# Scatter stage of a graph kernel: earlier gathers and extra-row product on GpSimd, an earlier block sum on VectorE

## The chip, the cores and the metric

The kernel runs on one core of one Trainium2 chip. The metric is the device time of one launch in microseconds; the kernel before takes 11706.68 us, the median of three runs (11703.26 to 11707.83).

## The reference, cut to what matters

A graph has 12500 nodes with 64 features and 412500 edges (200000 random pairs in both directions, and one loop for each node), sorted by destination node `row`; `col` is the other end. Three layers of learned edge masks and one plain graph convolution follow each other:

```
for l in range(3):
    h = relu(concat(relu(x[row]@nb_W+nb_b), relu(x[col]@self_W+self_b)) @ att1_W + att1_b)
    mask = clip(sigmoid(h @ att2_W + att2_b) * 1.5 - 0.45, 0, 1)
    d = clip((segment_sum(mask, row) + 1e-6) ** -0.5, 0, 10)
    x = segment_sum(mask * d[row] * d[col] * x[col], row)     # scatter stage
    out += x
x = layernorm(x0 + out)
p = segment_sum(deg[row]**-0.5 * deg[col]**-0.5 * x[col], row)  # scatter stage
result = layernorm(x + relu(p @ weight + bias))
```

Each segment sum is one pass of the scatter stage, so the stage runs four times. The scale of the destination node is applied after the pass, that of the source node before it, and in the last pass every mask is 1.

## The kernel before, in words

The nodes are cut into 98 blocks of 128. A block of destination nodes owns 51 tiles of 128 edge slots: 49 tiles (two for 64 slots of each of the 98 source blocks, packed by halves) and 2 extra tiles for edges that did not fit. The 51 tiles form seven groups of 8, 8, 7, 7, 7, 7 and 7 tiles; group 6 has 5 ordinary tiles and the 2 extra ones. Each group has a PSUM bank of its own, and an eighth bank takes the block's sum. Selections are made by matrix products with one-hot matrices in fp8, which lie in DRAM and are loaded for each block by SyncE. The float32 node table is held as three bf16 planes whose sum is exact.

Before all this the edges are sorted, the one-hots are made, and in each layer the edge stage (lines 848 and 867) computes the masks. The scatter stage follows. For one block it does, group by group:

1. TensorE `cols` (line 848): looks the source rows up, 6 products of 128x64 for a tile, into the bank of the group.
2. VectorE `weighted` (line 1401): bank times mask, into plane 0 of the tile buffer `yrl` in float32.
3. ScalarE (line 742): casts the upper half (bf16) of plane 0 back into the bank.
4. VectorE `rest` (line 1408): plane 0 minus the bank, into plane 1. This is the remainder.
5. GpSimd `low_planes` (line 635): plane 1 minus its own upper half, into plane 2.
6. TensorE `scatter` (line 910): the three planes times the row one-hots, 128x192 for a tile, added up over all 51 tiles in the sum bank.

After the last group VectorE `sums` (line 1413) adds the three parts of the sum bank into the result. The extra tiles have no `cols`: GpSimd gathers their rows by two indirect DMAs (line 560, called by `gather_extra`; index copied by ScalarE at line 717) and multiplies them with the masks (`extra_rows`, line 623) into plane 0 of group 6. ScalarE's cast of group 6 waits for that product.

Each engine executes its queue in a written order, and semaphores tie the queues. TensorE's order for block t, with the scatters of the block before marked by a prime, is: cols 0, scatter 3', cols 1, scatter 4', scatter 5', cols 2, scatter 6', cols 3, cols 4, scatter 0, cols 5, scatter 1, cols 6, scatter 2. VectorE's is: weighted 0, weighted 1, rest 0, weighted 2, rest 1, sums of the block before, weighted 3, rest 2, and so on to rest 6. GpSimd's is: low 0, gather 0, low 1, low 2, gather 1, low 3, low 4, extra product, low 5, low 6. `sums` waits for scatter 6' (line 1412), and scatter 0 waits for `sums` (line 905), since both use the sum bank. Gather 0 waits for the last remainder of the block before and for its indices (lines 605 and 606). Rest g waits for the cast of g, low g for rest g, scatter g for low g. SyncE's loads for a block (`segment_loads`, line 467) wait for scatters and lookups of the block before.

Of the kernel before, what the change touches and what calls it, by code (L numbers as in the profile page):

```python
# [20 lines left out]
NG = 7  # L21
# [23 lines left out]
def wait_alone(eng, sem, value):  # L45

    eng.wait_ge(sem, value)
    eng.nop(nofuse=True)


def gnn_kernel(nc, x, src, dst, nb_W, nb_b, self_W, self_b, att1_W, att1_b, att2_W, att2_b,
# [8 lines left out]
    XT = XP * S // P  # L60
# [22 lines left out]
    with ExitStack() as ctx:  # L83
# [138 lines left out]
        xd_d = nc.dram_tensor("xd_table", [NP, C], F32, kind="Internal").ap()  # L222
# [106 lines left out]
        def tiles(a):  # L329
            return a.rearrange("p (t c) -> p t c", c=C)  # L330
# [32 lines left out]
        def value(eng, e):  # L363
            return e if isinstance(e, int) else eng.snap(e)

        def over_rows(eng, t0, n0, body):

            body(value(eng, t0), value(eng, n0), 0, False)
            with eng.Fori(0, NB - 1) as i:
                body(eng.snap(t0 + 1 + i), eng.snap(n0 + 1 + i), eng.snap(i + 1), True)  # L370
# [170 lines left out]
        def _(pool):  # L541
# [17 lines left out]
            def gather(to, table_d, index, done):  # L559
                nc.gpsimd.indirect_dma_start(out=to, out_offset=None, in_=table_d,  # L560
                                             in_offset=bass.IndirectOffsetOnAxis(ap=index, axis=0)).then_inc(done, 16)
# [25 lines left out]
            with pool.Fori(0, NB // 2) as i:  # L587
                for u in range(2):
                    t = pool.snap(i * 2 + u)
# [12 lines left out]
            def gather_extra(t, k, table_d):  # L602

                if k == 0:
                    wait_alone(pool, z_used, t * NG + NG)
                    wait_alone(pool, ix_ready, t + 1)
                gather(xg[:, k * C:(k + 1) * C], table_d, ixb[:, k:k + 1], xg_in)
# [9 lines left out]
            def low_planes(t0, layer):  # L617

                def extra_rows(t, m, R):

                    wait_alone(pool, xg_in, t * (16 * XT) + 16 * XT)
                    wait_alone(pool, sc_ps, m * NG + NG)
                    nc.gpsimd.tensor_tensor(tiles(yrl[:, 0, MT * C:]), tiles(xg[:]),
                                            mask_all[:, bass.ds(R * TT + MT, XT)].unsqueeze(2).to_broadcast([P, XT, C]),
                                            ALU.mult).then_inc(y_extra, 1)

                def block_of_rows(t, m, R, late):
                    for g, ts in enumerate(GROUPS):
                        if g in (1, 3):
                            gather_extra(t, g // 2, xd_d)  # L630
                        if g == NG - 2:
                            extra_rows(t, m, R)
                        a, b = ts[0], ts[-1] + 1
                        wait_alone(pool, z_used, t * NG + g + 1 + NG)
                        nc.gpsimd.tensor_tensor(tiles(yrl[:, 2, a * C:b * C]), tiles(yrl[:, 1, a * C:b * C]), upper[:, 1, a:b, :],  # L635
                                                ALU.subtract).then_inc(low_ready, 1)
                over_rows(pool, t0, layer * NB, block_of_rows)
# [349 lines left out]
        def _(dve):  # L987
# [70 lines left out]
            for k in SORT_T:  # L1058
# [14 lines left out]
                for q in range(2):  # L1073
                    dve.wait_ge(turned, n - 8 + 4 * (q + 1))
                    g = A[0].rearrange("p (t h q s) -> p t h q s", t=2, h=1, q=2)[:, :, 0, q, :]
# [155 lines left out]
            with dve.Fori(0, NB // 2) as i:  # L1231
                for u in range(2):
                    t = dve.snap(i * 2 + u)
# [160 lines left out]
            def segment_sums(t0, layer, to):  # L1394
                def weighted(t, m, R, g):
                    a, b = CUTS[g], CUTS[g + 1]
                    wait_alone(dve, sc_ps, m * NG + g + 1)
                    wait_alone(dve, z_ps, t * NG + g + 1 + NG)

                    at = min(b, MT)  # L1400
                    v.tensor_tensor(tiles(yrl[:, 0, a * C:at * C]), tiles(z_banks[g][:, 0:(at - a) * C]),  # L1401
                                    mask_all[:, bass.ds(R * TT + a, at - a)].unsqueeze(2).to_broadcast([P, at - a, C]),
                                    ALU.mult).then_inc(y_ready, 1)

                def rest(m, g):
                    a, b = CUTS[g], CUTS[g + 1]
                    wait_alone(dve, high_ps, m * NG + g + 1)
                    v.tensor_tensor(yrl[:, 1, a * C:b * C], yrl[:, 0, a * C:b * C], z_banks[g][:, 0:(b - a) * C],  # L1408
                                    ALU.subtract).then_inc(z_used, 1)

                def sums(m, R):
                    wait_alone(dve, sc_ps, m * NG + 2 * NG)
                    v.tensor_reduce(to[:, bass.ds(R * C, C)], sum_bank[:, 0:NPL * C].rearrange("p (l c) -> p c l", l=NPL),  # L1413
                                    AX_X, ALU.add).then_inc(or_done, 1)

                def block_of_rows(t, m, R, late):
                    for g in range(NG):
                        if g == 3 and late:
                            sums(value(dve, m - 1), value(dve, R - 1))
                        weighted(t, m, R, g)  # L1420
                        if g:
                            rest(m, g - 1)
                    rest(m, NG - 1)
                over_rows(dve, t0, layer * NB, block_of_rows)
                sums(value(dve, layer * NB + NB - 1), NB - 1)
                wait_alone(dve, or_done, value(dve, t0 + NB + 1))
# [164 lines left out]
```

## Time and profile before

| | |
|---|---|
| median of three runs | 11706.68 us |
| profiled execution | 11699.11 us, span 11697.2 us |
| TensorE, matmul / weight load | 8008.6 us (68%) / 7189.3 us (61%) |
| VectorE, ScalarE, GpSimd | 8862.4 (76%), 2053.1 (18%), 5111.7 us (44%) |
| granted TensorE clock, mean | 0.875 |

Busy times are those of one profiled execution over its whole span, the sort at the start included, in which TensorE mostly rests. The four scatter passes lie at about 4184 to 5333 us, 6684 to 7830, 9195 to 10340 and 10430 to 11545. What ends a wait is inferred from semaphore events; ends of matrix products are modelled.

### The profile page before, as it was taken

How to read it: one execution, taken by the hardware profiler on the slowest of the kernel's cores; microseconds unless marked ns; L12 is line 12 of the kernel's file. 1: busy time of each engine (PE TensorE's matmuls, PEld its weight loads, DVE VectorE, ACT ScalarE, POOL GpSimd, SP SyncE). 2: the span in 40 equal slices, each digit the busy share in tenths (PEclk: the TensorE clock that was granted, in tenths of full speed). 3: DMA queues.
4: the chain of work that ended last, by engine and by line, in shares of the span. 5: the costliest groups of instructions: out<-in, count | busy, mean ns of one | idle time of the engine just before them, and what ended most of it. 6: DMA issues, size and time to landing. Idle time of an engine off the chain costs nothing. (4 is left out here: it accounts for less than half of the span.)

```text
span 11697.2 us, 698717 instructions
## 1 busy us (share of the span) xinstructions
PE 8008.6 (68%) x283527; PEld 7189.3 (61%) x283527; DVE 8862.4 (76%) x13461; ACT 2053.1 (18%) x4351; POOL 5111.7 (44%) x4992
## 2 busy tenths in 40 slices
PE   0110000002899979997999899988999899969996
PEld 0110000001899977776999777777999777758785
DVE  9995199998777777776777777767777777777775
ACT  0000000001000023332000133330000233323332
POOL 0003644443111157772111277761111577757773
PEclk9755555556999999998999999999999999989997
DMA  1000177775777755554777655536777555545552
GB/s 24 0 0 17 21 278 299 302 299 206 209 212 212 213 148 146 146 146 125 213 211 214 182 146 146 145 107 194 213 211 214 152 146 145 147 112 149 149 150 75
DMA packets 950042, 1878.35 MB, mean 161 GB/s; under 512 B 254498, under 2 KB 688904, under 8 KB 924424
## 3 DMA queue, kind: packets, MB, share of 16 engines
q1 hardware_dynamic: 881574, 1581.28, 45.5%
q10 hardware_dynamic: 14112, 242.46, 4.9%
q0 software_dynamic: 54272, 53.46, 2.1%
q8 instruction: 56, 0.92, 0.0%
q14 instruction: 28, 0.23, 0.0%
HBM read 1590.47 MB, written 286.27 MB: 160 GB/s over the span
## 5 line engine op out<-in xcount | busy, mean ns | idle before, releaser
L848 PE MATMUL bank<-tab,extra 128*64 128x64 bf16 x201684 | 3950.8, 197 | 385.3 <-DVEq L1300 176.4
L848 PEld LDWEIGHTS bank<-tab,extra 128*64 128x64 fp8e4 x201684 | 3534.4, 112 | 845.4 <-issue 793.3
L635 POOL TENSOR_TENSOR planes<-planes 128x448 f32<-128x448 f32 (+1 forms) x2744 | 2612.8, 967 | 1044.0 <-DVE planes L1408 1028.9
L1408 DVE TENSOR_TENSOR planes<-planes,bank 128x448 f32<-128x448 f32 (+1 forms) x2744 | 1736.2, 633 | 956.1 <-ACT bank L742 956.1
L910 PE MATMUL bank<-planes,extra 128*128 128x192 bf16 x19992 | 2137.2, 247 | 374.6 <-DVE x_cur L1413 253.4
L742 ACT CAST bank<-planes 128x448 f32<-128x448 bf16 (+1 forms) x2744 | 1514.9, 552 | 2739.6 <-DVE planes L1401 1573.4
L1401 DVE TENSOR_TENSOR planes<-bank,mask_all 128x448 f32<-128x448 f32 (+2 forms) x2744 | 1669.3, 620 | 357.5 <-PE bank L848 256.4
L910 PEld LDWEIGHTS bank<-planes,extra 128*128 128x128 fp8e4 x19992 | 1582.0, 96 | 573.5 <-issue 437.8
L560 POOL DMA_INDIRECT xg<-q_table,ixb x588 | 565.7, 962 | 3067.9 <-ACT ixb L717 2825.1
L1335 DVE SCALAR_TENSOR_TENSOR extra<-bank,a2w 128x448 f32<-128x448 f32 (+1 forms) x2058 | 1292.2, 640 | 591.4 <-PE bank L867 521.3
L867 PE MATMUL bank<-plb,extra 128*128 128x64 bf16 x44982 | 1569.0, 193 | 10.4 <-issue 10.2
L867 PEld LDWEIGHTS bank<-plb,extra 128*128 128x128 fp8e4 x44982 | 1394.0, 98 | 71.7 <-issue 11.5
L1342 DVE TENSOR_REDUCE lg<-extra 128x7 f32<-128x448 f32 (+1 forms) x2058 | 1268.9, 628 | 0.0
L832 PE MATMUL bank<-ident,extra 128*64 128x128 f32 x392 | 67.6, 326 | 1411.8 <-POOL extra L657 1394.5
L591 POOL COPY total<-work 128x51 bf16 x98 | 647.2, 6604 | 735.7 <-DVE planes L1240 674.2
L832 PEld LDWEIGHTS bank<-ident,extra 128*64 128x64 f32 x392 | 47.4, 131 | 1431.1 <-issue 1426.5
L560 POOL DMA_INDIRECT xg<-xd_table,ixb x784 | 759.6, 969 | 126.0 <-issue 68.3
L1240 DVE TENSOR_TENSOR planes<-iota_bf,total 128x6528 fp8e4<-128x6528 bf16 x98 | 683.2, 6972 | 0.0
L726 ACT COPY plb<-planes 128x192 bf16 (+1 forms) x294 | 103.2, 351 | 2680.3 <-PE bank L867 2663.3
L560 POOL DMA_INDIRECT work<-run_samples,total x99 | 99.2, 1002 | 1049.5 <-DVEq L1123 1019.6
L802 PE MATMUL bank<-ident,tab 128*128 128x128 f32 x224 | 39.9, 361 | 753.8 <-DVE tab L1060 753.8
L802 PEld LDWEIGHTS bank<-ident,tab 128*128 128x128 f32 x224 | 38.2, 195 | 755.9 <-issue 421.8
(216 smaller groups left out, 4968.8 us busy)
## 6 DMA issues: line engine op xcount, KB each, us to landing
extra<-one_hots SPq DMA_DIRECT2D x1666, 368.0 KB, 3.2
extra<-one_hots SPq DMA_DIRECT2D x2646, 224.0 KB, 3.6
one_hots<-planes ACTq DMA_DIRECT2D x98, 2416.0 KB, 12.3
extra<-one_hots SPq DMA_DIRECT2D x686, 192.0 KB, 2.4
tab<-slot_rows_cols SPq DMA_DIRECT2D x49, 1600.0 KB, 12.1
extra<-slot_rows_cols SPq DMA_DIRECT2D x49, 1600.0 KB, 12.1
p_planes<-planes SPq DMA_DIRECT2D x3, 4704.0 KB, 20.0
xd_table<-work SPq DMA_DIRECT2D x4, 3136.0 KB, 16.5
```

Source lines behind the costliest of these rows:

```text
L560: nc.gpsimd.indirect_dma_start(out=to, out_offset=None, in_=table_d, in_offset=bass.IndirectOffsetOnAxis(ap=index, axis=0)).then_inc(done, 16)
L591: nc.gpsimd.tensor_copy(rt[:, u, :], rowl[:, bass.ds(t * TT, TT)]).then_inc(rt_ready, 1)
L635: nc.gpsimd.tensor_tensor(tiles(yrl[:, 2, a * C:b * C]), tiles(yrl[:, 1, a * C:b * C]), upper[:, 1, a:b, :], ALU.subtract).then_inc(low_re ...
L742: nc.scalar.copy(tiles(z_banks[g][:, 0:(b - a) * C]), upper[:, 0, a:b, :]).then_inc(high_ps, 1)
L848: mm = pe.matmul(z_banks[g][half * S:(half + 1) * S, i * C:(i + 1) * C], oct_[:, k * P + half * S:k * P + (half + 1) * S], tab[:, at:at + ...
L867: mm = pe.matmul(z_banks[g][:, i * C:(i + 1) * C], ort[:, k * P:(k + 1) * P], plb[:, pl * C:(pl + 1) * C], start=False, stop=True, skip_gr ...
L910: mm = pe.matmul(sum_bank[:, 0:NPL * C], orr[:, k * P:(k + 1) * P], upper[:, :, k, :], start=(k == 0), stop=(k == TT - 1))
L1240: ins = v.tensor_tensor(oh[u][:, TS + MS:OHW].rearrange("p (t n) -> p t n", n=P), iota_bf[:].unsqueeze(1).to_broadcast(whole), rt[:, u, :] ...
L1335: v.scalar_tensor_tensor(tiles(yv[g % 3][:, 0:w]), tiles(z_banks[g][:, 0:w]), 0.0, a2w[:].unsqueeze(1).to_broadcast([P, w // C, C]), ALU.m ...
L1342: v.tensor_reduce(lg[:, k0:k1], tiles(yv[g % 3][:, 0:(k1 - k0) * C]), AX_X, ALU.add).then_inc(lg_done, 1)
L1401: v.tensor_tensor(tiles(yrl[:, 0, a * C:at * C]), tiles(z_banks[g][:, 0:(at - a) * C]), mask_all[:, bass.ds(R * TT + a, at - a)].unsqueeze ...
L1408: v.tensor_tensor(yrl[:, 1, a * C:b * C], yrl[:, 0, a * C:b * C], z_banks[g][:, 0:(b - a) * C], ALU.subtract).then_inc(z_used, 1)
```

## The change

Two queues are reordered. GpSimd's order for a block becomes: gather 0, low 0, gather 1, low 1, low 2, low 3, extra product, low 4, low 5, low 6. VectorE's becomes: weighted 0, weighted 1, rest 0, sums of the block before, weighted 2, rest 1, weighted 3, and so on. `XT` is 2 and `NG` is 7, so the extra product moves from ahead of low 5 to ahead of low 4. No instruction and no wait is added or taken away.

```
                 def block_of_rows(t, m, R, late):          # GpSimd, low_planes
                     for g, ts in enumerate(GROUPS):
-                        if g in (1, 3):
-                            gather_extra(t, g // 2, xd_d)
-                        if g == NG - 2:
+                        if g < XT:
+                            gather_extra(t, g, xd_d)
+                        if g == 4:
                             extra_rows(t, m, R)

                 def block_of_rows(t, m, R, late):          # VectorE, segment_sums
                     for g in range(NG):
-                        if g == 3 and late:
+                        if g == 2 and late:
                             sums(value(dve, m - 1), value(dve, R - 1))
                         weighted(t, m, R, g)
                         if g:
```

## Rows read from the trace of the kernel before

**Rows 1.** Windows: one edge stretch, and 96 blocks of the first scatter pass.

```profile
core 0: us, PE busy (x) PEld busy (x) DVE busy (x) ACT busy (x) POOL busy (x), PEclk, DMA share, GB/s
...
3400.00:3600.00 200.00, 196.02 (x8303) 187.01 (x8301) 157.43 (x350) 14.44 (x49) 31.84 (x33) 1.00 0.71 213
...
4196.50:5315.70 1119.20, 1025.58 (x33136) 882.03 (x33131) 795.58 (x1441) 389.43 (x768) 859.66 (x960) 1.00 0.52 146
```

**Rows 2.** Waits of the whole trace: total us, times, longest us.

```profile
ACT bank L742 <- POOL planes L623: 1163.2, 392, 5.4
...
PE bank L910 <- DVE x_cur L1413: 253.4, 289, 0.9
...
PE bank L910 <- DVE total L1413: 65.9, 94, 0.7
```

**Rows 3.** Line 910: TensorE sat idle before it until (us, times).

```profile
  POOL planes L635: 28.4, 51
```

**Rows 4.** Timeline of one block: start us, us, engine, line [idle before <-releaser].

```profile
4511.47 1.04 POOL L635 TENSOR_TENSOR planes<-planes 128x512 f32<-128x512 f32 x1 [1.53 <-DVE planes L1408]
...
4512.37 0.35 DVE L1413 TENSOR_REDUCE x_cur<-bank 128x192 f32 x1
...
4512.65 0.98 POOL L560 DMA_INDIRECT xg<-xd_table,ixb  x1
...
4513.17 0.61 DVE L1408 TENSOR_TENSOR planes<-planes,bank 128x448 f32<-128x448 f32 x1
4513.17 0.84 PE L910 MATMUL bank<-planes,extra 128*128 128x192 bf16 x8 [0.88 <-DVE x_cur L1413]
...
4513.66 1.93 POOL L635 TENSOR_TENSOR planes<-planes 128x512 f32<-128x512 f32 x2
...
4513.94 0.86 PE L848 MATMUL bank<-tab,extra 128*64 128x64 bf16 x42
...
4514.85 0.84 PE L910 MATMUL bank<-planes,extra 128*128 128x192 bf16 x8
4515.02 0.62 DVE L1401 TENSOR_TENSOR planes<-bank,mask_all 128x448 f32<-128x448 f32 x1 [0.18 <-PE bank L848]
...
4515.75 0.96 POOL L560 DMA_INDIRECT xg<-xd_table,ixb  x1 [0.16 <-issue]
...
4516.72 1.83 POOL L635 TENSOR_TENSOR planes<-planes 128x448 f32<-128x448 f32 x2
...
4518.57 0.95 PE L848 MATMUL bank<-tab,extra 128*64 128x64 bf16 x48
4518.71 0.40 POOL L623 TENSOR_TENSOR planes<-xg,mask_all 128x128 f32<-128x128 f32 x1 [0.16 <-PE bank L910]
...
4519.20 0.54 ACT L742 CAST bank<-planes 128x448 f32<-128x448 bf16 x1 [2.93 <-POOL planes L623]
...
4519.84 0.62 DVE L1408 TENSOR_TENSOR planes<-planes,bank 128x448 f32<-128x448 f32 x1 [2.22 <-ACT bank L742]
...
4520.63 0.19 ACT L717 COPY ixb<-colx 128x2 int32 x1 [0.90 <-DVE planes L1408]
4520.76 1.29 DVE L1401 TENSOR_TENSOR planes<-bank,mask_all 128x512 f32<-128x512 f32 x2 [0.30 <-issue]
...
4521.54 1.19 ACT L742 CAST bank<-planes 128x512 f32<-128x512 bf16 x2 [0.72 <-DVE planes L1401]
4521.68 0.76 PE L910 MATMUL bank<-planes,extra 128*128 128x192 bf16 x7
4522.23 0.69 DVE L1408 TENSOR_TENSOR planes<-planes,bank 128x512 f32<-128x512 f32 x1 [0.19 <-ACT bank L742]
...
4523.07 1.04 POOL L635 TENSOR_TENSOR planes<-planes 128x512 f32<-128x512 f32 x1 [1.53 <-DVE planes L1408]
```

**Rows 5.** DMA issues: KB each, us to landing.

```profile
extra<-one_hots SPq DMA_DIRECT2D x1666, 368.0 KB, 3.2
```

**Rows 6.** Timeline of GpSimd in a longer block, second gather and extra product.

```profile
4841.66 0.95 POOL L560 DMA_INDIRECT xg<-xd_table,ixb  x1 [1.74 <-issue]
...
4845.50 0.40 POOL L623 TENSOR_TENSOR planes<-xg,mask_all 128x128 f32<-128x128 f32 x1 [1.03 <-DMA xg<-xd_table,ixb]
```

**Rows 7.** Tile xg: who waited for its gathers (us, times).

```profile
  POOL planes L623: 5.2, 7
```

## The prediction

> **What bounds the kernel now.** I read the windows first. In the first scatter pass 96 blocks take 1119.20 us, 11.66 each, with TensorE's matmuls busy 92% of it at a granted clock of 1.00 (2.4 GHz), VectorE 71% and GpSimd 77% [rows 1]. No engine is full, so a ring of waits sets the pace. The table of waits names two: ScalarE's cast of group 6 waits 1163.2 us for the extra product, in all 392 blocks, and TensorE's scatters wait 253.4 + 65.9 = 319.3 us for the block sum, 383 times [rows 2]; and 28.4 us for low planes [rows 3].
>
> The timeline tells which is the cause. From low 0 at 4511.47 to the next low 0 at 4523.07 are 11.60 us. GpSimd goes without a pause from low 0 through gather 0 (12.65), low 1 and low 2 (13.66), gather 1 (15.75), low 3 and low 4 (16.72) to the extra product (18.71). The cast of group 6 starts 0.09 after that ends (19.20, after 2.93 idle), rest 6 behind it (19.84, after 2.22 idle), then weighted 0 and 1 of the next block (20.76), cast 0 (21.54), rest 0 (22.23), low 0 [rows 4]. Every step starts when the one before ends: this is the ring that sets 11.60. TensorE's 0.88 us wait ahead of scatter 0 (4513.17) is where its own slack lies: nothing of the ring passes through it, since weighted 6 is done long before the cast it feeds.
>
> **What the ring becomes.** Times in this part are from [rows 4].
> - Gather 0 leaves it. It goes ahead of low 0, where GpSimd sat idle for 1.53 us. It needs the index copy, done at 4520.82, and GpSimd's low 6 ends later than that (the idle before 4523.07 begins at 4521.54). So 0.98 us of gather lies in 1.53 of idle. Start to start it took 13.66 - 12.65 = 1.01 and the gap before it (12.65 - 12.51 = 0.14): 1.15 off the ring at most; I take 1.12, since one turn-over between kinds of instruction stays.
> - Low 4 leaves it, as the extra product now stands ahead: half of 1.83, 0.91. Low 4's reader, scatter 4, comes in the next block after cols 1, so low 4, 0.4 us later in its queue than it would be, delays nobody.
> - Gather 1 stays inside, between low 0 and low 1 rather than low 2 and low 3: no change.
> Ring: 11.60 - 1.12 - 0.91 = 9.57 us.
>
> **What is late next: TensorE.** With the ring at 9.57 its own queue is the longest: 11.60 less the 0.88 wait is 10.72 in the block shown, and over 96 blocks 11.66 less some 0.87 a block (253.4 / 289) is 10.79 [rows 1, 2]. In the steady state the waits of 319.3 us go and GpSimd and VectorE follow TensorE.
>
> Does everything meet that pace? GpSimd is busy 859.66 / 96 = 8.95 us a block [rows 1], some 9.6 with its gaps. VectorE is busy 8.3. Four paths deserve a sum:
> - cols 1 to scatter 0. TensorE's own distance is 4513.17 + 10.72 - 4518.57 = 5.32 us. The path: the product 0.95, 0.22 until VectorE starts (4515.02 against the end 14.80 of the lookup that began at 4513.94), weighted 1 0.60, rest 0 0.69, 0.14, low 0 1.04, and up to 0.45 (sums end 12.72, scatter 13.17) to scatter 0: 4.1. Slack 1.2.
> - The moved sums. They wait for scatter 6', behind cols 2 in TensorE's queue, and now weighted 2, rest 1 and everything behind wait with them. Scatter 6' starts at 4521.68 and takes 0.76, plus 0.22 to VectorE; from sums to the second next instruction's start is 0.80 (12.37 to 13.17), rest 1 0.69, 0.14, low 1 1.04, 0.15 to scatter 1: 3.80. Scatter 1 comes 4514.85 + 11.60 - 4521.68 = 4.77 after scatter 6' with the 0.88 wait, so 3.89 without it. Slack 0.09, and 0.16 at the 10.79 of the pass. This is the tightest place. The whole ring through it is 3.80 + (4521.68 - 4514.85) = 10.63, against 10.72 to 10.79.
> - Scatter 0 for the sums: 0.98 + 0.35 + 0.45 = 1.78 after scatter 6' starts; TensorE gets there 4513.17 + 10.72 - 4521.68 = 2.21 after. Slack 0.4. At the old place weighted 2 and rest 1 would run while scatter 6' is still at work, so the sums would come little later; I give this edit no gain of its own.
> - The landing of gather 1. It starts about 5.1 us ahead of the extra product in the new order (0.96, two steps of low, low 3, and the wait of low 1 for its remainder); before it was 18.71 - 15.75 = 2.96, and the product waited for the landing 7 times in 392 [rows 7]. So it is hidden.
>
> In a sentence apart: the Trainium skill (DMA: Bandwidth & Descriptors, Anatomy of one DMA) gives a DMA issued by GpSimd a fixed cost of about 2.0 us; by that the landing would fit under either distance, and the sum is the same.
>
> SyncE's loads wait for events of the same queue. The row one-hots for scatter 0 are asked for after scatter 2 of the block before, ahead of cols 1, and wanted 5.3 us or more later; a load lands in 3.2 [rows 5]. Traffic goes from 146 to 158 GB/s; the edge stage moves 213 [rows 1]. Hidden.
>
> **Clock.** In the edge stage TensorE is 98% busy at a granted clock of 1.00 [rows 1], so I put no price on a fuller TensorE.
>
> **The sum.** Waits for the block sum: -319.3. Waits for low planes, 28.4 [rows 3]: seven blocks had a gather whose issue stalled 1.74 instead of 0.16 us and then a late landing ([rows 6, 7]); they lengthen the ring by 1.58 + 1.03 - 0.16 = 2.45 each, 17. With the new slacks I estimate 0.5 each remains: -13. The rest (drains at the ends of four passes) stays. The tight path of the sums will cost something in some blocks: bounds 0 and 0.2 us a block (78 us); nearest is the slack above zero: +5. Sum -327, on the profiled execution 11699.1 gives 11372. The median lies 7.6 above that execution: 11380.
>
> How far from both sides: if TensorE never waited, -347.7: 11359. If the tight path is short by 0.2 us a block, 11458. My reading of TensorE's own queue is good to some 0.02 a block, 8 us. Range 11350 to 11450.
>
> The Trainium skill (Perfetto Trace Analysis, Identifying the Most-Contended Engine) says that matmul busy time is a bad measure and the busy share of weight loads a good one. By it TensorE is busy only 882.03 / 96 = 9.19 us a block, would not be the next bound, and the ring of 9.57 would be: that is rival A. The trace speaks against it here: outside the 0.88 wait, each product group in the block starts as the one before ends.
>
> **Rivals.**
> - A. TensorE's queue shrinks with the ring to 9.57: 2.03 us times 392 = 796 off, 10911. For it: weight loads only 79% busy. Against: the matmuls alone are busy 10.68 a block (1025.58 / 96) [rows 1]. Chance 0.01.
> - B. The ring through the sums is longer than I add up, or gather 1 between low 0 and low 1 stalls in most blocks as in [rows 6]: low 1 is then 0.7 late, and less the slack TensorE loses 0.3 to 0.5. Block 11.1 to 11.3; with 0.4 us, +157: 11537. For it: the slack is only 0.1 to 0.2, and the gathers' starts come 2.3 us apart rather than 3.1. Against: 7 stalls in 784 gathers. Chance 0.12.
> - C. The gain is eaten: the sums, put ahead of weighted 2, hold VectorE by the whole 0.8 us. Time as before, 11707. It asks for a latency 0.9 us longer than any seen in the block. Chance 0.04.
> - D. Slower. Both gathers of a block stall as the one in [rows 6] did (1.58 more each), since they come closer together and the first lies just behind low 6. GpSimd's queue would be 9.6 + 3.2 = 12.8 us and set the pace: +1.2 * 392 = +470: 12177. It decides from 2.0 us of stalls a block. For it: such stalls exist. Against: they are rare at 3.1 us distance, and 2.3 is not much nearer. Chance 0.03.
> - That the change does nothing because TensorE is bound already: excluded by its 319.3 us of waits.
>
> **How the numbers follow.** Forecast 0.80, A 0.01, B 0.12, C 0.04, D 0.03. Of the forecast nearly all lies in 11350 to 11450, and a little of B reaches it: 0.8. A difference under 0.2% (23 us) can hardly be told from none. Faster: forecast, A, B: 0.93. Same: C, 0.04. Slower: 0.03.
>
> **What would show it.** The starts of low 0 lie 10.7 to 10.8 us apart; TensorE's waits for line 1413 fall from 319.3 to under 40 us; in 96 blocks matmuls are busy about 99%; ScalarE waits less for line 623 than 2.93 a block, and the cast of group 6 starts close to weighted 6's end; gather 0 stands in GpSimd's idle time ahead of low 0. New waits of TensorE for line 635 at scatter 1 would show B; a row of sums with an idle time before it put down to line 910, and VectorE late for all of the block, C; long issue times before line 560, D.

## The result and the profile after

The changed kernel takes 11314.5 us (median of 8 runs, 11311.7 to 11321.5); the kernel before took 11705.1 us (median of 8) beside it. The ratio is 0.9668, 95% interval 0.9657 to 0.9678: 391 us less, 1.00 us for each of the 392 blocks. Forecast were 11380 us and 11350 to 11450. The direction was right, the time lies 35 us below the range.

The costliest groups of TensorE's line 910, first two lines of the kernel before, then of the changed one (busy us, mean ns | idle before, what ended most of it):

```profile
L910 PE MATMUL bank<-planes,extra 128*128 128x192 bf16 x19992 | 2137.2, 247 | 374.6 <-DVE x_cur L1413 253.4
...
L910 PEld LDWEIGHTS bank<-planes,extra 128*128 128x128 fp8e4 x19992 | 1582.0, 96 | 573.5 <-issue 437.8
```

```profile
L910 PE MATMUL bank<-planes,extra 128*128 128x192 bf16 x19992 | 2099.5, 248 | 42.8 <-POOL planes L635 9.7
...
L910 PEld LDWEIGHTS bank<-planes,extra 128*128 128x128 fp8e4 x19992 | 1588.5, 96 | 180.3 <-issue 24.4
```

The waits for the block sum [rows 2] are gone. But the matmul row accounts for only 374.6 - 42.8 = 332 us of idle time, and 38 us more of "busy". The weight loads' idle time falls by 573.5 - 180.3 = 393 us, and the two profiled executions lie 382 us apart (spans 11697.2 and 11315.7 us). The same work of line 910, nearly the same mean time of one, and two different answers on how long TensorE stood still.

One stop that the matmul row hides lies between scatters 4' and 5', which stand in one row of 14 products, first before, then changed:

```profile
4519.07 0.93 POOL L635 TENSOR_TENSOR planes<-planes 128x448 f32<-128x448 f32 x1
...
4519.46 1.45 PE L910 MATMUL bank<-planes,extra 128*128 128x192 bf16 x14
```

```profile
4512.60 1.36 PE L910 MATMUL bank<-planes,extra 128*128 128x192 bf16 x14
```

In the kernel before, low 5 ends at 4520.00 and scatter 5', in the middle of its row, must wait for it: 1.45 us instead of 1.36. Over 392 blocks 0.09 us each are 35 of the 38.

A window of the first pass of the changed kernel, a little under 96 blocks (columns as in [rows 1]):

```profile
4196.20:5213.00 1016.80, 1007.07 (x33013) 880.58 (x33009) 797.27 (x1437) 388.06 (x765) 852.33 (x957) 1.00 0.57 160
```

Matmuls are now busy 99% of it, against 92% in [rows 1]; the granted clock is 1.00 in both. One block of the changed kernel, to be held against [rows 4]:

```profile
4503.74 1.04 POOL L635 TENSOR_TENSOR planes<-planes 128x512 f32<-128x512 f32 x1 [0.23 <-DVE planes L1408]
...
4513.14 0.98 POOL L560 DMA_INDIRECT xg<-xd_table,ixb  x1 [0.23 <-issue]
...
4514.34 1.04 POOL L635 TENSOR_TENSOR planes<-planes 128x512 f32<-128x512 f32 x1 [0.22 <-DVE planes L1408]
...
4514.68 0.77 PE L910 MATMUL bank<-planes,extra 128*128 128x192 bf16 x7
...
4515.38 1.41 PEld L848 LDWEIGHTS bank<-tab,extra 128*64 128x64 fp8e4 x84 [0.16 <-issue]
...
4515.53 0.96 POOL L560 DMA_INDIRECT xg<-xd_table,ixb  x1
4515.65 0.36 DVE L1413 TENSOR_REDUCE x_cur<-bank 128x192 f32 x1 [1.46 <-PE bank L910]
4516.06 0.62 DVE L1401 TENSOR_TENSOR planes<-bank,mask_all 128x448 f32<-128x448 f32 x1
4516.60 0.68 DVE L1408 TENSOR_TENSOR planes<-planes,bank 128x512 f32<-128x512 f32 x1
...
4516.92 0.64 PEld L910 LDWEIGHTS bank<-planes,extra 128*128 128x128 fp8e4 x8
4516.95 0.84 PE L910 MATMUL bank<-planes,extra 128*128 128x192 bf16 x8
...
4517.43 3.06 POOL L635 TENSOR_TENSOR planes<-planes 128x512 f32<-128x512 f32 x3 [0.94 <-DVE planes L1408]
...
4517.72 0.86 PE L848 MATMUL bank<-tab,extra 128*64 128x64 bf16 x42
...
4518.61 0.84 PE L910 MATMUL bank<-planes,extra 128*128 128x192 bf16 x8
...
4520.44 0.40 POOL L623 TENSOR_TENSOR planes<-xg,mask_all 128x128 f32<-128x128 f32 x1
...
4521.07 0.54 ACT L742 CAST bank<-planes 128x448 f32<-128x448 bf16 x1 [0.51 <-DVE planes L1401]
```

Low 0 comes every 10.60 us (4503.74, 4514.34), not 11.60. Gather 0 (4513.14) stands in what was idle time. The cast of group 6 no longer waits for the extra product but for weighted 6. The sums wait 1.46 us for scatter 6' (4514.68), and weighted 2 and rest 1 wait behind them; low 1, the first of three at 4517.43, ends at 4518.47, and scatter 1 starts 0.14 later at 4518.61.

### The profile page after: what moved, and what is told of

Read it like the earlier page. It is cut to its first block and busy times, and to the rows that moved or that the text cites. A ratio compares the mean times of both kernels' runs of the same rounds, so it can differ in the third digit from the quotient of the medians.

```text
span 11315.7 us, 698717 instructions
## 1 busy us (share of the span) xinstructions
PE 7957.2 (70%) x283527; PEld 7200.0 (64%) x283527; DVE 8875.6 (78%) x13461; ACT 2053.6 (18%) x4351; POOL 5107.1 (45%) x4992
## 5 line engine op out<-in xcount | busy, mean ns | idle before, releaser
L910 PE MATMUL bank<-planes,extra 128*128 128x192 bf16 x19992 | 2099.5, 248 | 42.8 <-POOL planes L635 9.7
L1401 DVE TENSOR_TENSOR planes<-bank,mask_all 128x448 f32<-128x448 f32 (+2 forms) x2744 | 1704.0, 621 | 221.8 <-PE bank L910 88.6
L910 PEld LDWEIGHTS bank<-planes,extra 128*128 128x128 fp8e4 x19992 | 1588.5, 96 | 180.3 <-issue 24.4
```

The lines of the kernel that those rows point to most:

```text
L910: mm = pe.matmul(sum_bank[:, 0:NPL * C], orr[:, k * P:(k + 1) * P], upper[:, :, k, :], start=(k == 0), stop=(k == TT - 1))
```

## The experiments

Each ratio is against the kernel before on the same chip. The kernel before took 11705, 11653, 11673 and 11669 us on the chips of the four comparisons, the changed one 11314.5 and 11316.0 on two of them. Where two kernels did not run on one chip, their times are held together as they are: from chip to chip the changed kernel moved by 2 us and GpSimd's order alone by 1. "Block" is the distance of the first and the last `sums` of a pass's loop, divided by 96, in the first pass: 11.66 us before, 10.63 us changed.

### GpSimd's order alone, and the sums alone

The first undoes the move of `sums` in the changed kernel; the second makes only that move.

```
-                        if g == 2 and late:        # GpSimd's new order kept
+                        if g == 3 and late:
                             sums(...)
```

> GpSimd's new order with the sums at their old place. Theory: the ring through GpSimd was the only limit, and behind it stands TensorE's own queue, 10.6 us a block and not the 10.79 of the prediction; the sums add nothing. So this kernel runs as the changed one: 11310 to 11330 us, low 0 every 10.6 us. Rival: the earlier sums are the part that the prediction valued too low; with them at the old place scatter 0 still waits for them 0.1 to 0.4 us a block: 11355 to 11470.

> The kernel with GpSimd's new order alone a second time, on this call's chip. The changed kernel took 11314.5 and 11316.0 us on two chips, whatever the kernel before took there (11705 and 11673), so absolute times of the two can be held together. Theory: the sums ahead of weighted 2 cost 0.06 us a block, as scatter 1 then waits for low 1: 11280 to 11295 us. Rival: they cost nothing and the 11284.6 was the chip: 11305 to 11325.

Measured: 11284.6 us (ratio 0.9684, 0.9668 to 0.9701) and, on another chip, 11285.2 us (0.9669, 0.9653 to 0.9685). Block 10.57 in both. The first time lies below both ranges that were expected, so the earlier sums are no gain but a cost; the second lies in the range expected of it. TensorE in this kernel:

```profile
4502.58 1.41 PEld L848 LDWEIGHTS bank<-tab,extra 128*64 128x64 fp8e4 x84 [0.16 <-issue]
...
4504.12 0.64 PEld L910 LDWEIGHTS bank<-planes,extra 128*128 128x128 fp8e4 x8
...
4504.92 0.86 PE L848 MATMUL bank<-tab,extra 128*64 128x64 bf16 x42
...
4505.71 0.85 PE L910 MATMUL bank<-planes,extra 128*128 128x192 bf16 x8
```

Scatter 1 follows cols 5 after 0.79 us here, and after 0.89 in the changed kernel (4517.72 to 4518.61), where it waits for low 1. So GpSimd's order brings everything, and the earlier sums cost some 30 us of it. The two kernels did not run on one chip, and their ratios (0.9684 and 0.9669 against 0.9668 and 0.9695) do not tell them apart; the times of two chips each and the blocks (10.57 twice, against 10.63 and 10.65) do.

> Sums ahead of weighted 2, GpSimd's queue as before. Theory: the ring through GpSimd stays at 11.60 us a block, so the time stays, 11690 to 11715, and TensorE waits somewhere else. Rival: the sums' wait of 319 us was a cost of its own and part of it goes: 11500 to 11650.

Measured: 11653.7 us, ratio 1.0002 (0.9993 to 1.0012), no difference. Line 910 in this kernel, "sat idle before it until" (us, times):

```profile
  POOL planes L635: 346.5, 738
```

TensorE's waits for `sums` (319.3 us, [rows 2]) have become waits for low planes (28.4 us before, [rows 3]). The ring was elsewhere.

### The gathers alone, and the extra product alone

```
# gathers alone                          # extra product alone
-  if g in (1, 3):                       -  if g == NG - 2:
-      gather_extra(t, g // 2, xd_d)     +  if g == 4:
+  if g < XT:                                extra_rows(t, m, R)
+      gather_extra(t, g, xd_d)
```

> Only the gathers are moved ahead of low 0 and low 1; the extra product stays ahead of low 5. Theory: the ring shrinks by gather 0 alone to 11.60 - 1.12 = 10.48 us, under TensorE's 10.6, so this edit brings all or nearly all: 11315 to 11345. Rival: the gains of both moves are needed, as TensorE's queue is shorter than I think: 11400 to 11550.

> Only the extra product is moved, ahead of low 4; gathers at their old places. Theory: ring 11.60 - 0.91 = 10.69 us, just above TensorE's 10.6: 11345 to 11365. Rival: gather 1 now starts only some 2.0 us ahead of the product and its landing ends the wait; a landing of 2.6 us and more makes the block 11.1 to 11.2 us: 11500 to 11550.

Both missed. The gathers alone: 11399.4 us, 0.9783 (0.9767 to 0.9800), block 10.85. The extra product alone: 1.0010 (1.0000 to 1.0019), no gain, block 11.58. GpSimd in the latter, timeline, and its waits over the trace; the last line is the same wait in the kernel before:

```profile
4500.25 0.96 POOL L560 DMA_INDIRECT xg<-xd_table,ixb  x1 [0.16 <-issue]
...
4501.23 0.94 POOL L635 TENSOR_TENSOR planes<-planes 128x448 f32<-128x448 f32 x1
...
4503.18 0.40 POOL L623 TENSOR_TENSOR planes<-xg,mask_all 128x128 f32<-128x128 f32 x1 [1.00 <-PE bank L910]
...
POOL planes L623 <- DMA xg<-xd_table,ixb: 196.9, 217, 2.3
POOL planes L623 <- PE bank L910: 181.6, 175, 2.5
...
POOL planes L623 <- PE bank L910: 66.1, 231, 1.4
```

The product starts 2.93 us after gather 1 does, and 2.96 in [rows 4], where low 4 still stands between them. In all 392 blocks GpSimd waits ahead of it, 0.97 us on average, about the time of the low plane that was taken away. The product waits for two things, the landing and scatter 6'. Half of its waits are put down to the landing; the other half to line 910, though scatter 6' is long done when the product's turn comes (in this block it ends some 7 us earlier), so they too are waits for the landing. In the kernel before, 231 such waits stood under the name of line 910, beside the 7 of [rows 7].

The gathers alone stopped at 10.85 us, where the prediction's ring would allow 10.48. Its timeline:

```profile
4501.36 1.04 POOL L635 TENSOR_TENSOR planes<-planes 128x512 f32<-128x512 f32 x1 [0.21 <-DVE planes L1408]
...
4501.92 1.56 PEld L848 LDWEIGHTS bank<-tab,extra 128*64 128x64 fp8e4 x84 [0.16 <-issue]
...
4502.64 0.35 DVE L1413 TENSOR_REDUCE x_cur<-bank 128x192 f32 x1
...
4503.76 0.64 PEld L910 LDWEIGHTS bank<-planes,extra 128*128 128x128 fp8e4 x8 [0.27 <-issue]
...
4504.56 0.86 PE L848 MATMUL bank<-tab,extra 128*64 128x64 bf16 x42
...
4505.64 0.62 DVE L1401 TENSOR_TENSOR planes<-bank,mask_all 128x448 f32<-128x448 f32 x1 [0.36 <-PE bank L848]
...
4506.18 0.61 DVE L1408 TENSOR_TENSOR planes<-planes,bank 128x448 f32<-128x448 f32 x1
...
4506.93 0.93 POOL L635 TENSOR_TENSOR planes<-planes 128x448 f32<-128x448 f32 x1 [0.58 <-DVE planes L1408]
...
4507.82 0.40 POOL L623 TENSOR_TENSOR planes<-xg,mask_all 128x128 f32<-128x128 f32 x1
```

Cols 5 on TensorE (4504.56), weighted 5 (4505.64), rest 4 behind it in VectorE's queue (4506.18), low 4 (4506.93, after 0.58 us of idle time), extra product: GpSimd follows TensorE here. The way back, from GpSimd to TensorE, is not closed: low 0 ends at 4502.40 and the sums at 4502.99, and scatter 0 starts its weight loads only at 4503.76. In the whole trace TensorE waits for low planes ahead of line 910 14 times (13.1 us) and never for the sums. What differs from GpSimd's order alone is the stretch from cols 3 to scatter 0: 1.84 us by the weight loads (4501.92 to 4503.76), against 1.54 there (4502.58 to 4504.12), and the blocks differ by 0.28. TensorE itself stands still for a moment there, with no event beside it in the trace. The same stop returns below, under less work for TensorE. Its cause is open, and so is why it is gone when the extra product moves too.

### The second gather one low plane earlier

```
-  if g in (1, 3):                       # beside the extra product at g == 4
-      gather_extra(t, g // 2, xd_d)
+  if g in (1, 2):
+      gather_extra(t, g - 1, xd_d)
```

> As the kernel with only the extra product moved (which brought nothing), but gather 1 stands ahead of low 2 instead of low 3: low 0, gather 0, low 1, gather 1, low 2, low 3, extra product, low 4 to 6; sums at the old place. Theory: in the kernel before, the ring runs through the landing of gather 1, 2.9 us from its start, under which low 3 and low 4 lie; so low 4 alone cannot leave it, but a gather that starts one low plane (0.9 us) earlier makes the ring 10.7 us and the ratio 0.969 to 0.975. Rival: the product's move brings nothing for another reason than the landing (scatter 4 waits for low 4, say): ratio 0.99 to 1.00.

Measured: 0.9746 (0.9730 to 0.9763), block 10.80. The two rows again:

```profile
4502.27 0.95 POOL L560 DMA_INDIRECT xg<-xd_table,ixb  x1 [0.16 <-DVE planes L1408]
...
4505.14 0.40 POOL L623 TENSOR_TENSOR planes<-xg,mask_all 128x128 f32<-128x128 f32 x1
```

The product starts 2.87 us after gather 1; in this block without a wait, since low 2 and low 3 fill the time. Over 97 blocks of the first pass the median of this distance is 3.00 us, and 3.01 in the kernel before. Moving one gather past one low plane turned a move that brought nothing into one that brings 298 us. This shows the landing as a part of the ring.

### Less work for TensorE

A third of the lookups' products of groups 0 and 1 is left out, the part of the third bf16 plane; `cols` takes the number of planes as its third argument.

```
-  cols(t, g).then_inc(z_ps, 1)
+  cols(t, g, NPL - 1 if g < 2 else NPL).then_inc(z_ps, 1)
```

> The kernel before, with the third plane's product left out in the lookups of groups 0 and 1 of the scatter stage: 32 of 294 products a block, 32 * 18 ns = 0.57 us of TensorE. Theory: the ring through GpSimd sets the block, TensorE has room: same time, ratio 0.998 to 1.001. Rival: TensorE's work sits in the ring: up to 0.57 * 392 = 224 us less, ratio 0.981.

> The same 32 products of a block left out, on the kernel with GpSimd's new order and the sums at the old place (0.968). Theory: there TensorE's queue is the bound, so 0.45 to 0.57 us a block go, as far as the ring of some 9.6 to 10.0 us allows: ratio 0.949 to 0.953. Rival: a ring of waits still sets the 10.52 us: ratio 0.966 to 0.969.

> The changed kernel with the third plane's product left out in the lookups of groups 0 and 1 of the scatter stage (32 * 18 ns = 0.57 us of TensorE a block). On GpSimd's order alone this brought only 0.25 us, and scatter 0 started 0.77 us after the sums. Theory: there the late sums are the next limit; here they are early, and both TensorE's queue and the ring from scatter 1 to scatter 6', sums, weighted 2, rest 1, low 1 hold the products left out, so all 0.57 us go: 11085 to 11120 us. Rival: another ring lies at 10.3 us in both: 11170 to 11200.

On the kernel before: 0.9994 (0.9984 to 1.0004), nothing, though the busy time of its lookups' weight loads fell by 201 us (3534.4 to 3333.6), 0.51 a block. With GpSimd's new order: 11187 us (0.9585, 0.9569 to 0.9601), 98 less than without the edit. On the changed kernel: 11185 us (0.9584, 0.9568 to 0.9600), 131 less, block 10.34. The second missed both of its ranges; the third came out as its rival said. So TensorE's queue had no part in the bound before and has one after; but of 0.51 us only 0.25 and 0.33 went. My reason for the first of them, the late sums, fell with the second: there the sums are early, and the time is the same. What both have in common is visible in TensorE's weight loads, here in the changed kernel with fewer products:

```profile
4504.47 1.58 PEld L848 LDWEIGHTS bank<-tab,extra 128*64 128x64 fp8e4 x84 [0.16 <-issue]
...
4506.30 0.64 PEld L910 LDWEIGHTS bank<-planes,extra 128*128 128x128 fp8e4 x8 [0.25 <-issue]
```

Cols 3 to scatter 0 takes 1.83 us, and 1.54 in the changed kernel (4515.38 to 4516.92) with the same 84 products, so this stop gives back 0.29 of the 0.51 us. 0.17 of it is a hole in cols 4 at which no semaphore event stands. It is the stop of the gathers-alone kernel; GpSimd's order alone has none. Why TensorE runs dry there was not found, so it is not known what other limit, if any, lies at 10.3 us.

### Longer runs of one kind on TensorE

```
-  BEFORE = ((3,), (4, 5), (6,), (), (), (), ())
+  BEFORE = ((), (3, 4, 5), (6,), (), (), (), ())
...
-  if g >= 4:
-      scatter(t, m, g - 4)
+  for k in {4: (0,), 6: (1, 2)}.get(g, ()):
+      scatter(t, m, k)
```

> GpSimd's order alone, and TensorE's queue in longer runs of one kind: cols 0, cols 1, scatters 3', 4', 5', cols 2, scatter 6', cols 3, cols 4, scatter 0, cols 5, cols 6, scatters 1, 2. The first lookup behind a scatter starts its weight load 0.16 us late each time, 6 times a block; here it is 4 times. Theory: TensorE's queue sets the block, so up to 0.32 us go, but no more than the 0.25 us of the run with fewer products: 11185 to 11220. Rival: the gap is not tied to the switch, or the later scatters 1 and 3' delay others: 11270 to 11330.

> The same order of TensorE's queue on the changed kernel (sums ahead of weighted 2). Scatter 1 comes 0.6 us later in the queue, so it no longer waits for low 1. Theory: 0.32 us of switches and 0.1 us of that wait go: 11150 to 11190. Rival: no gain from fewer switches: 11275 to 11320.

Measured: 11119.0 us (0.9527, 0.9511 to 0.9543) with the sums at the old place, 11198.4 us (0.9595, 0.9579 to 0.9611) on the changed kernel. Weight loads in the first of them, one block:

```profile
4501.18 1.22 PEld L848 LDWEIGHTS bank<-tab,extra 128*64 128x64 fp8e4 x72 [0.16 <-issue]
...
4503.83 1.60 PEld L848 LDWEIGHTS bank<-tab,extra 128*64 128x64 fp8e4 x96 [0.16 <-issue]
...
4507.40 0.75 PEld L848 LDWEIGHTS bank<-tab,extra 128*64 128x64 fp8e4 x42 [0.16 <-issue]
...
4508.90 1.41 PEld L848 LDWEIGHTS bank<-tab,extra 128*64 128x64 fp8e4 x84 [0.16 <-issue]
...
4510.47 0.64 PEld L910 LDWEIGHTS bank<-planes,extra 128*128 128x128 fp8e4 x8 [0.16 <-issue]
```

Four gaps of 0.16 us ahead of a lookup where there were six, and every one behind a scatter. The gain over the kernel with GpSimd's order alone is 166 us, 0.42 a block, more than was expected and more than the two gaps (0.32): there are fewer turns from lookup to scatter as well. The block is 10.12 us. The second kernel missed its range by 8 us. TensorE in it:

```profile
4506.30 1.61 PEld L848 LDWEIGHTS bank<-tab,extra 128*64 128x64 fp8e4 x84 [0.16 <-issue]
...
4508.10 0.64 PEld L910 LDWEIGHTS bank<-planes,extra 128*128 128x128 fp8e4 x8 [0.20 <-issue]
```

Cols 3 to scatter 0 takes 1.80 us here, and 1.57 in the first (4508.90 to 4510.47); that difference of 0.23 is about what parts them (79 us, 0.20 a block). The first is the fastest kernel of this study: 550 us less than the kernel before, and 196 less than the changed one. A window of it, in columns as in [rows 1]:

```profile
4400.00:5000.00 600.00, 594.80 (x20472) 542.92 (x20471) 497.74 (x892) 241.08 (x476) 531.89 (x595) 1.00 0.60 169
```

Matmuls are busy 99% here and in the changed kernel, though its block is 0.5 us shorter with the same products. The weight loads tell the kernels apart: 79% in [rows 1], 87% changed, 90% here.

### The changed kernel again

> The changed kernel itself, unchanged, so that it stands on one chip with the kernels of this call. Both theories expect the ratio of its first measurement, 0.966 to 0.968. Its trace should show a block of 10.6 us again, with scatter 1 starting 0.14 us after low 1 ends.

Measured: 11316.0 us, 0.9695 (0.9679 to 0.9711); block 10.65. The ratio missed the expected 0.966 to 0.968 only because the kernel before ran 32 us faster on this chip; the changed kernel's own time stayed within 2 us. That only the kernel before varies from chip to chip (11653 to 11705) would fit a ring through a memory landing, but no run tests it.

## Why the prediction was right and where it was wrong

**The limit before: right, with one member missing.** The ring through GpSimd's queue, the extra product, the cast of group 6, rest 6 and weighted 0 set the 11.60 us, and TensorE had room. Taking away TensorE's work and taking away its wait for the sums changed nothing (0.9994, 1.0002). The landing of gather 1 was missing from it, see below.

**TensorE's queue as the next limit: wrong in size.** This is the step that put the time outside the range: the term -319.3, TensorE's waits for the sums as all that its queue has to spare. "11.60 less the 0.88 wait is 10.72", 10.79 over the pass, measured 10.60 and 10.63, and 10.57 where the sums cost nothing. I subtracted from the period the waits that the matmul row shows, and took the rest for work. That row counts idle time from a modelled end and merges groups that follow closely, so shorter stops lay inside its busy time: the 38 us by which it shrank, most of them scatter 5' waiting for low 5. The weight loads' row had them: 573.5 us of idle before line 910, against 180.3 in the changed kernel. "If TensorE never waited, -347.7: 11359" was therefore no lower bound. Of the 65 us between forecast and result 54 lie in this sum (11372 for the profiled execution, measured 11317.6); the other 11 are the step from there to the median, taken as +7.6 and measured as -3.1. I had weighed the Trainium skill's advice (Perfetto Trace Analysis, Identifying the Most-Contended Engine), to judge TensorE by the busy share of its weight loads, and put it aside because groups seemed to follow each other without a gap. That reason was wrong, as the gaps of 0.16 us and the stop at scatter 5' show, and the trace agrees with the advice: the weight loads' idle time held the gain, and matmuls read 99% busy in kernels of 10.63 and 10.12 us a block, weight loads 87% and 90%. The strong form I tested, rival A with a bound of 9.19 us of weight loads a block, did not come either: part of the weight loads' idle time belongs to the work, as the six gaps of 0.16 us show.

**Gather 0 leaves the ring: right** as far as seen. It lies at 4513.14 in former idle time, and with both gathers moved 254 us go. No run moves it alone.

**"Low 4 leaves it", 0.91: wrong by itself.** Low 3 and low 4 ran under the landing of gather 1, some 2.9 us from the gather's start. I took the seven cases of [rows 7] for all; 231 more stood under the name of line 910. Low 4's removal is worth something only because gather 1 starts earlier in the same change. "Gather 1 stays inside: no change" was wrong for the same reason; its place decides. The Trainium skill (DMA: Bandwidth & Descriptors, Anatomy of one DMA) gives about 2.0 us as the fixed cost of such a DMA; the trace agrees if it is counted from the end of the 0.96 us instruction: here it is 2.9 from its start, so 1.9 behind its end. The two errors did not reach the forecast only because both moves are made together and the ring stays a microsecond below TensorE's queue; that was luck. With the gathers alone the prediction's ring is 10.48 us and leaves the product's move nothing to bring; on one chip it brought 115 us more (11399.4 to 11284.6). They are TensorE's stop between cols 3 and scatter 0, which no step of the prediction has and whose cause is open.

**The sums.** "They wait for scatter 6' and everything behind waits with them" is what the trace shows, and scatter 1 was rightly named as the tightest place. The path was taken for 3.80 us and is 4518.61 - 4514.68 = 3.93: from sums to rest 1's start it takes 0.95, not 0.80. With TensorE's queue shorter than I thought, the slack of 0.09 to 0.16 became a wait. Forecast cost 5 us, measured some 30. The sign set down for rival C, sums idle for line 910, is there in all 392 blocks (575.5 us), at a cost of some 30 us and not of the whole gain. The ring through these sums, forecast at 10.63 us and held to be just under that queue, became the limit: 10.60 in the block shown.

**Stalled gathers, loads, clock: no effect seen.** In the changed kernel the extra product waits for the landing once (0.2 us) and under the name of line 910 twice (1.1 us). The granted clock stayed at 1.00 with matmuls 99% busy. Loads of one-hots ended three waits of TensorE in the whole trace, 128 us before and after alike.

## What to carry to other kernels

Read TensorE's own pace from the idle time of its weight loads, and compare it with a stretch in which nothing holds it; the matmul row hides stops of a tenth of a microsecond, and reads 99% in kernels whose blocks differ by 0.5 us. Where a queue holds both the issue of a transfer and its consumer, work between them is free until the landing, and moving it is worth nothing unless the issue moves too. A wait with two conditions can stand under the name of the wrong one: look when that one was done. Test each half of a two-part reordering alone: here one half brought the whole gain, and the other took back some 30 us.

## What the runs showed of the hardware that I had not expected

- At each turn from scatter products (128x128 weights) to lookup products (128x64 weights) TensorE's weight loads have a gap of 0.16 us; four turns a block instead of six, with fewer turns back, gave 0.42 us a block. What makes the gap was not tested.
- Where the extra product waits for the landing in every block (the product moved alone), it starts 2.79 to 4.43 us after the gather of 128 rows starts on GpSimd, median 2.88 over 97 blocks of the first pass; 0.96 of it is the instruction.
- In some kernels TensorE's weight loads have a hole of 0.17 us in the middle of a lookup group, with no event beside it, and then 0.25 us of idle ahead of the next scatter instead of 0.13. Its cause stays open.
